# Second half's layer norm and transposes emitted inside the first half, and packed constants, in an eight-core attention and FFN kernel

**Profiler page.** One profiled execution on the slowest core, in us unless ns is written; L12 is line 12 of the kernel. 1 busy time (PEld: TensorE's weight loads), 2 busy tenths in 40 slices (PEclk: granted clock), 3 DMA queues, 4 the chain that ended last, 5 costly groups with the idle time before them and its releaser, 6 DMA issues.

```text
span 872.4 us, 8410 instructions; the slowest of 8 cores (868.6 to 872.4 us)
## 1 busy us (share of the span) xinstructions
PE 671.4 (77%) x3024; PEld 298.0 (34%) x3024; DVE 237.7 (27%) x579; ACT 225.3 (26%) x323; POOL 27.5 (3%) x55
## 2 busy tenths in 40 slices
PE   0409048899840289999999999905999999999994
PEld 0104022234310144444444444403444444444441
DVE  0001920015556521221111122272111121212223
ACT  0033074434443321111222122214221211112222
POOL 0000000000000000000000000000000000000000
PEclk9958565579995579999999999955999999999998
DMA  7999300000000314444444111110244444410111
GB/s 135 176 171 283 120 0 1 0 1 2 0 1 2 46 23 75 72 73 73 76 84 82 27 48 49 49 48 1 48 78 81 84 73 72 73 25 25 49 49 72
DMA packets 12841, 53.40 MB, mean 61 GB/s; under 512 B 1792, under 2 KB 1920, under 8 KB 12288
## 3 DMA queue, kind: packets, MB, share of 16 engines
q0 software_dynamic: 7472, 35.65, 24.4%
q1 hardware_dynamic: 5328, 17.21, 5.5%
HBM read 80.12 MB, written 8.39 MB: 101 GB/s over the span
## 4 chain that ended last, share of the span: by engine, by line
PE 66%; SPq 9%; DVE 9%; ACT 7%; issue 7%; DMA 2%; DVEq 0%; ACTq 0%
PE pg L603 20%; PE pu L611 19%; PE pf L678 10%; PE pu L678 10%; SPq L67 9%; PE pb L347 4%; DMA x<-xin 2%; ACT t1a L422 2%; ACT xw L305 2%; DVE sqd L401 2%; PE pt L564 2%; ACT t1a L394 1%; PE pb L342 1%; DVE x2t L568 1%; DVE sta L525 1%
## 5 line engine op out<-in xcount | busy, mean ns | idle before, releaser
L603 PE MATMUL pg<-x2t,wgu 128*128 128x512 bf16 x768 | 177.8, 385 | 3.1 <-DVE x2t L568 1.9
L611 PE MATMUL pu<-x2t,wgu 128*128 128x512 bf16 x768 | 173.6, 379 | 0.0
L622 ACT ACTIVATE sil<-pg,z 128x512 bf16<-128x512 f32 x96 | 65.8, 687 | 256.9 <-PE pg L603 256.9
L603 PEld LDWEIGHTS pg<-x2t,wgu 128*128 128x128 bf16 x768 | 75.7, 99 | 97.7 <-issue 12.2
L611 PEld LDWEIGHTS pu<-x2t,wgu 128*128 128x128 bf16 x768 | 75.1, 98 | 90.6
L628 DVE SCALAR_TENSOR_TENSOR xw<-sil,pu 128x512 bf16<-128x512 bf16 x64 | 44.0, 688 | 185.1 <-PE pu L611 185.1
L564 PE MATMUL pt<-idb,x2s 128*128 128x128 bf16 x128 | 16.2, 306 | 82.2 <-ACT x2s L554 69.0
L224 PE MATMUL cp<-cubb,cbtb 128*128 128x512 bf16 x128 | 33.0, 426 | 55.4 <-DMA cubb<-cuT 34.0
L464 PE MATMUL pr<-hc,zt 128*128 128x512 bf16 x256 | 62.2, 387 | 7.5 <-ACT t1a L394 6.6
L678 PE MATMUL pf<-wdtb,xw 128*128 128x512 bf16 x256 | 57.9, 379 | 2.1 <-DVE hc L628 2.1
L347 PE MATMUL pb<-l0b,xw 128*128 128x512 bf16 (+3 forms) x128 | 35.6, 437 | 29.4 <-ACT xw L305 29.4
(11 more groups left out here) (88 smaller groups left out, 460.4 us busy)
## 6 DMA issues: line engine op xcount, KB each, us to landing
wgu<-wgu POOLq DMA_DIRECT2D x48, 512.0 KB, 5.3
x<-xin SPq DMA_DIRECT2D x16, 512.0 KB, 49.5
out<-x SPq DMA_DIRECT2D x16, 512.0 KB, 2.6
wdtb<-wdt POOLq DMA_DIRECT2D x1, 6144.0 KB, 69.5
cbtb<-cbt POOLq DMA_DIRECT2D x1, 2048.0 KB, 20.0
cubb<-cuT POOLq DMA_DIRECT2D x1, 2048.0 KB, 31.7
e0ms<-e0m SPq DMA_DIRECT2D x1, 256.0 KB, 2.8
m0bs<-m0b SPq DMA_DIRECT2D x1, 128.0 KB, 2.9
```

The lines of the kernel that those rows point to most:

```text
L603: pe_g[eta][c] = op("tensor", lambda e, sl=sl, c=c, d=d: e.matmul(PG[sl][:, 512 * c:512 * c + 512], WGU[sl][:, 128 * d:128 * d + 128], X2T ...
L611: pe_u[eta][c] = op("tensor", lambda e, sl=sl, c=c, d=d: e.matmul(PU[sl][:, 512 * c:512 * c + 512], WGU[sl][:, 1024 + 128 * d:1024 + 128 * ...
L622: sc_sil[eta][c] = op("scalar", lambda e, sl=sl, c=c: e.activation(SIL[sl][:, 512 * c:512 * c + 512], PG[sl][:, 512 * c:512 * c + 512], AF ...
```

**Timings so far.**

| | before |
|---|---|
| time, median of 2 runs | 874.65 us (874.12 to 875.18) |
| profiled execution: its own time, span of its slowest core | 874.01 us, 872.4 us |
| TensorE matmul busy | 671.4 us (77%) |
| VectorE busy | 237.7 us (27%) |
| ScalarE busy | 225.3 us (26%) |
| granted TensorE clock, mean of the slowest core | 0.877 of full |
| chain that ended last | TensorE 66%, SyncE's queue 9%, VectorE 9%, ScalarE 7%, issue 7%, DMA 2% |

**Computes.**

```python
def attn(x, bind_key, unbind_key, gate, decay):
    bound = circ_conv(x, bind_key)                 # over the 1024 features
    d = sigmoid(decay)
    decay_matrix = where(t >= s, d ** (t - s), 0)  # 2048 x 2048
    hologram = einsum('ts,bsd->btd', decay_matrix, bound)
    return x + gate * circ_corr(hologram, unbind_key)

def ffn(x, w_gate, w_up, w_down):                  # int32 weights, scale 1/127
    wg, wu, wd = (w / 127.0 for w in (w_gate, w_up, w_down))   # hidden 3072
    h = silu(x @ wg.T) * (x @ wu.T)
    return h @ wd.T

x = x + layernorm(attn(layernorm(x)))
x = x + layernorm(ffn(layernorm(x)))
```

**Change tried.** Three things. (1) The five constants are packed into two tensors and loaded by three DMAs on GpSimd's queue, ahead of the weights, instead of five on SyncE's queue ahead of x. (2) ScalarE waits for the last scaling of `HC` before the evictions of the scan. (3) The FFN's layer norm statistics and its normalise-and-transpose part become functions. For half 1 the statistics are emitted in half 0 behind the matmuls of pass 6 (ahead of that pass's silu and product), and the normalise-and-transpose part in half 0 behind down tile 5. TensorE's first pass of half 1 now waits for the eviction of down tile 7. The packing on the host and the views of the packed tiles are left out here.

```diff
-    dma("sync", E0M[:], e0m[:, :], "LDC")
-    dma("sync", M0B[:], m0b[:, :], "LDC")
-    dma("sync", DECB[:], decayb[:, :], "LDC")
-    dma("sync", GATB[:], gatebi[:, :], "LDC")
-    ld_consts = dma("sync", IDB[:], idbi[:, :], "LDC")
+    dma("gpsimd", CSTF[:], cstf[:, :], "LDC")          # 128 x 514 f32
+    dma("gpsimd", CSTB[:], cstb[:, 0:512], "LDC")
+    ld_consts = dma("gpsimd", IDBT[:], cstb[:, 512:640], "LDC")
...
+    w("scalar", "DV", dv_hcg)
     for I in range(NCH):
         w("tensor", "SC", sc_x1[4 * I + 3])
...
-    for hf in range(2):
+    def emit_ln2(hf, war_dv):
         tg0 = 8 * hf
-
+        w("vector", "DV", war_dv)
         for tl in range(8):
...
-        dv_ln2 = ln_combine(tg0, 8, M1c, R2s, NB2s, fold=INV127)
+        return ln_combine(tg0, 8, M1c, R2s, NB2s, fold=INV127)
+
+    def emit_x2pipe(hf, dv_ln2, psum_sc, psum_dv, prev_pe_tr):
+        tg0 = 8 * hf
+        PT = ffps["PT"]
...
             w("scalar", "DV", dv_ln2)
-            if tl >= 2:
-                w("scalar", "PE", pe_tr[tl - 2])
+            w("scalar", "PE", pe_tr[tl - 2] if tl >= 2 else prev_pe_tr[tl - 2])
...
             if tl == 0:
-                w("tensor", "SC", prev_half_sc)
-                w("tensor", "DV", prev_half_dv)
+                w("tensor", "SC", psum_sc)
+                w("tensor", "DV", psum_dv)
...
+    for hf in range(2):
+        tg0 = 8 * hf
+
         if hf == 0:
-            pt_scope.close()
+            dv_ln2_done = emit_ln2(0, 0)
+            sc_x2, pe_tr, dv_pt = emit_x2pipe(0, dv_ln2_done, prev_half_sc, prev_half_dv,
+                                              [pe_retr[15]] * 2)
+        else:
+            sc_x2, pe_tr, dv_pt = x2pipe_B
...
         for eta in range(NH):
             sl = eta % 2
+            if hf == 1 and eta == 0:
+                w("tensor", "SC", prev_dn_sc)
...
             slot_pe[sl] = pe_u[eta][1]
+            if hf == 0 and eta == 6:
+                dv_ln2_done = emit_ln2(1, dv_ln2_done)
             for c in range(2):
                 w("scalar", "PE", pe_g[eta][c])
...
             sc_cpf[tl] = dn_stage1(tl)
+            if hf == 0 and tl == 5:
+                x2pipe_B = emit_x2pipe(1, dv_ln2_done, sc_cpf[4], 0, pe_tr)
...
-        prev_half_sc = sc_cpf[7]
-        prev_half_dv = dv_xfin[tg0 + 7]
+        prev_dn_sc = sc_cpf[7]
```

More of the change, by code:

```diff
@@ L27, in build_nc @@
     cuT = nc.dram_tensor("cuT", [128, ND * 1024], F32, kind="ExternalInput")
[L28 to L32, removed]
+    cstf = nc.dram_tensor("cstf", [128, 514], F32, kind="ExternalInput")
+    cstb = nc.dram_tensor("cstb", [128, 640], BF16, kind="ExternalInput")
     wgu = nc.dram_tensor("wgu", [NH, 128, 2048], I32, kind="ExternalInput")
@@ L87, in build_nc @@
     WDTB = sb("wdtb", [128, NH * 1024], BF16)
-    IDB = sb("idb", [128, 128], BF16)
+    IDBT = sb("idb_s", [128, 128], BF16)
     M1c = sb("m1c", [128, 16], F32)
@@ L102, in build_nc @@
     Z128 = sb("z128", [128, 1], F32)
-    DECB = sb("decb", [128, 1], F32)
-    GATB = sb("gatb", [128, 1], F32)
     SIGc = sb("sigc", [128, 1], F32)
@@ L131, in build_nc, with __init__, __getitem__ @@
     CUBB = a2sb("cubb", [128, ND * 1024], BF16)
-    E0M = a2sb("e0ms", [128, 512], F32)
-    M0B = a2sb("m0bs", [128, 512], BF16)
     L0F = a2sb("l0f", [128, 512], BF16)
-    dma("sync", E0M[:], e0m[:, :], "LDC")
-    dma("sync", M0B[:], m0b[:, :], "LDC")
-    dma("sync", DECB[:], decayb[:, :], "LDC")
-    dma("sync", GATB[:], gatebi[:, :], "LDC")
-    ld_consts = dma("sync", IDB[:], idbi[:, :], "LDC")
+    CSTF = a2sb("cstf_s", [128, 514], F32)
+    CSTB = a2sb("cstb_s", [128, 512], BF16)
+    class _CV:
+        def __init__(self, T, f0, fN):
+            self.T, self.f0, self.fN = T, f0, fN
+        def __getitem__(self, key):
+            if key == slice(None):
+                return self.T[:, self.f0:self.f0 + self.fN]
+            p, f = key
+            fs = self.f0 + (f.start or 0)
+            fe = self.f0 + (f.stop if f.stop is not None else self.fN)
+            return self.T[p, fs:fe]
+    E0M = _CV(CSTF, 0, 512)
+    DECB = _CV(CSTF, 512, 1)
+    GATB = _CV(CSTF, 513, 1)
+    M0B = _CV(CSTB, 0, 512)
+    IDB = IDBT
+    dma("gpsimd", CSTF[:], cstf[:, :], "LDC")
+    dma("gpsimd", CSTB[:], cstb[:, 0:512], "LDC")
+    ld_consts = dma("gpsimd", IDBT[:], cstb[:, 512:640], "LDC")
     for t in range(TN):
@@ L501, in build_nc @@
     ffps = {}
+    prev_dn_sc = 0
     slot_pe = [0, 0]
@@ L570, in build_nc @@
                 PT[...].rearrange("p (d t) -> p d t", d=ND)[:, :, :]), "DV")
-        if hf == 0:
-            pt_scope.close()
+        return sc_x2, pe_tr, dv_pt
+    pt_scope = ExitStack()
+    ffps["PT"] = pt_scope.enter_context(nc.psum_tensor("pt", [128, 1024], BF16))
+    pt_scope.close()
+    dv_ln2_done = 0
+    x2pipe_B = None
+    for hf in range(2):
+        tg0 = 8 * hf
+        if hf == 0:
+            dv_ln2_done = emit_ln2(0, 0)
[3 more added lines that the diff above has]
+            sc_x2, pe_tr, dv_pt = x2pipe_B
         if phases <= 4:
@@ L752 @@
     e0m = np.maximum(jj - ii, 0).astype(np.float32)
-    m0b = (jj >= ii).astype(ml_dtypes.bfloat16)
-    decayb = np.ascontiguousarray(np.broadcast_to(decay, (128, 1)).astype(np.float32))
-    gatebi = np.ascontiguousarray(np.broadcast_to(gate, (128, 1)).astype(np.float32))
-    idbi = np.eye(128, dtype=ml_dtypes.bfloat16)
+    cstf = np.ascontiguousarray(np.concatenate(
+        [e0m, np.broadcast_to(decay, (128, 1)).astype(np.float32),
+         np.broadcast_to(gate, (128, 1)).astype(np.float32)], axis=1))
+    cstb = np.ascontiguousarray(np.concatenate(
+        [(jj >= ii).astype(ml_dtypes.bfloat16), np.eye(128, dtype=ml_dtypes.bfloat16)], axis=1))
     wgt = wg.reshape(NH, 128, ND, 128).transpose(0, 3, 2, 1).reshape(NH, 128, 1024)
@@ L767 @@
             xin=np.ascontiguousarray(x[c].reshape(TN, 128, 1024).transpose(1, 0, 2).reshape(128, TN * 1024)),
-            cbt=cbt, cuT=cuT, e0m=e0m, m0b=m0b,
-            decayb=decayb, gatebi=gatebi, idbi=idbi,
+            cbt=cbt, cuT=cuT, cstf=cstf, cstb=cstb,
             wgu=wgu_h, wdt=wdt,
```

**Outcome.** New time over old: 0.9847, so faster.

| | before | after |
|---|---|---|
| time, median | 875.39 us (6 runs) | 861.78 us (861.38 to 863.8, 7 runs) |
| ratio to the kernel before, 95% interval | 1 | 0.9847 (0.9828 to 0.9865) |
| profiled execution: its own time, span of its slowest core | 874.01 us, 872.4 us | 861.35 us, 859.8 us |
| VectorE, ScalarE busy | 237.7, 225.3 us | 237.3, 227.9 us |
| granted TensorE clock, slowest core | 0.877 | 0.888 |

The account below looks back on a forecast made before the run. TensorE was taken to set the time, except at the 44.2 us seam. Left over there: 1.3 + 5.8 + 16 + 2 = 25 us, a gain of 19, plus 1 at the start; forecast 855 us, range 848 to 862.

Parts of the forecast that it names:

- The statistics hold back the product of pass 6, and pass 8 waits 5.8 us.: Half 0: statistics sit in VectorE's order between the products of passes 5 and 6; TensorE stands 5.8 us before pass 8.
- the 19.6 us of the forecast: End of pass 5 to pass 8's possible start: 0.8 + 14.9 + 1.3 + 0.5, two silus and one product; wanted after 13.8.
- one common term for the clock: TensorE clock loss after the moved work: 1 to 3 us may follow, entered in the sum as 2 us.
- one term of 1.3 us for the two: ScalarE's table loads, to square root and back to silu: 1.28 us each, 1.3 us in the 19.6 us count.
- The transposes cost 17.5 us between the down tiles, 14 if the clock is still full there; taken as 16.: Between down tiles 5 and 6: waits of 1.1 + 1.25 + 0.4 us, then 0.94 + 1.01 us a tile; 16 in the sum.
- The start gives 0 to 2 us, in the middle 1.: Kernel start: the wait for x, ending at 96.4 us, sets the order; x issued some 2 us earlier gains 0 to 2.
- The added wait of ScalarE for the scaled `HC`: Scan at the start: claimed to be over before ScalarE's first eviction; no cost was given to it.
- forecast left over 25.1 us: Of 44.2 us at the seam, 1.3 + 5.8 + 16 + 2 stay, stated as 25 us, for a gain of 19.
- seam 0.3 more: Between the halves: TensorE still waits for the last eviction, 1.1 us plus a handover, forecast as 1.3 us.
- The way in which I saw it ending within 2%: Clock falls in both new stalls, 2.8 us each, transposes stay slow: gain 14 us, time 860.6 us; within 2% had 0.36.

**Why the prediction was right, and what it mis-sized.**

The measured outcome, a gain of 13.6 us (875.39 to 861.78), comes from the seam between the halves. On the slowest core TensorE's gap from the last down matmul to the first gate matmul shrank from 41.5 to 1.6 us, and the gate block behind it, which had been 2.8 us too long, took 3.61 us instead of 6.26. Of these 44.3 us 32.5 stayed or came back, as waits, transposes and slow clock. The difference, 11.8 us, is nearly all of the 12.6 us between the spans of the slowest cores. With the transposes alone put back at the seam the kernel took 866.7 us, so that the statistics (with the packed constants) gave 8.7 of the gain and the transposes 4.9. The forecast was 855 us with a range of 848 to 862. The direction and the places were right; the time lies at the upper end of the range, 6.8 us over the middle. The outcome given the better chance, faster by over 2% (0.62), did not come; the kernel ended within 2%, which had 0.36.

- *The statistics hold back the product of pass 6, and pass 8 waits 5.8 us.* Right: 5.8 us. From the end of pass 5 (356.7 us) to the start of pass 8 (376.3) it is the 19.6 us of the forecast. What I had in one common term for the clock was too small: the gate block behind this wait alone took 5.84 us instead of 3.45, and on other cores up to 6.26. With the statistics spread over eight passes the kernel took 853.8 us, so the pair of stall and clock cost 7.9 us (7.4 by the ratios). Both table loads that I had named were there, at 371.08 and 372.69 us in ScalarE's timeline of the kernel after. The sum of the forecast had one term of 1.3 us for the two, rightly, since VectorE finishes the statistics during the second (until 373.5 us):

```profile
371.08 1.28 ACT L284 ACT_TABLE_LOAD   x1 [17.00 <-DVE ws L281]
372.37 0.30 ACT L284 ACTIVATE ws<-ws,epsc 128x8 f32<-128x8 f32 x1
372.69 1.28 ACT L651 ACT_TABLE_LOAD   x1
373.99 2.42 ACT L651 ACTIVATE sil<-pg,z 128x512 bf16<-128x512 f32 x4
```

  The Trainium skill, "ScalarE: Activation LUTs", section "What ACT_TABLE_LOAD costs", gives a load of about 1283 ns and a drain of about 1380 ns with every switch, 2.66 us together. The load agrees (1.28 us). The drain doesn't show here: ScalarE's next instruction starts 1.29 and 1.30 us after the start of the load, so the measurement decides for 1.3 us a switch.

- *The transposes cost 17.5 us between the down tiles, 14 if the clock is still full there; taken as 16.* The pessimistic number was the right one: 17.3 us. TensorE had stood for 2.6 us before the first transpose, and the clock was down from it on: from 555 to 570 us it is 0.50 of full, the 1.2 GHz level, where TensorE is busy for 8.1 of 15 us. With the transposes in twos between groups of down matmuls, in two banks, two tiles stood in the chain for 0.89 us and the kernel took 845.9 us, 15.9 less than with the full change, of which a part is a shorter wait for weights (below). So the price of this part was mostly how it was queued, one block, one PSUM bank and a half clock, and not the transposes; what each of the three cost was not measured alone.

- *A clock loss of 2 us in all.* This was the mis-sized term. The forecast took 1 to 3 us for all stalls together. On the slowest core it was 2.4 behind the statistics, 1.1 behind the transposes, 0.2 at the seam and 1.8 behind the late weights: 5.5 us.

- *The wait for weights was missing from the sum.* With the seam closed, the store of the last down tile of half 0 (512 KB) is issued at 601.6 us, right behind the weights of pass 2 (601.0); the store ahead of it has landed by 601.3. Weights and store are in flight together, and the weights land after 8.2 us instead of about 5.3. A pass is 6.9 us, so TensorE waits: 2.3 us on the slowest core, and 0.5 to 2.0 on the seven others. In the kernel before, these stores fell into the seam. When both were put off to pass 5, the wait was gone at pass 2 and came back at the next load they met (8.97 us, a wait of 3.0), and the kernel took 862.4 us; when they were put behind the last load of weights, these waits went and the kernel took 860.4 us. That is in line with the Trainium skill, "DMA: Bandwidth & Descriptors", section "Issuing engines are not separate DMA queues": DMAs of different engines run on the same 16 DMA engines and interleave.

- *The start gives 0 to 2 us, in the middle 1.* x landed 2.1 us earlier and the first gate block started 0.3 us earlier on the slowest core, 0.9 in the mean of the eight (312.58 to 311.66). With the constants put back alone the kernel took 863.2 us, and its ratio to before was 0.9847 again, so no gain of the packing shows in the whole time. The added wait of ScalarE for the scaled `HC` cost nothing in the trace: the scaling ends at 114.2 us, ScalarE's first eviction of the scan starts at 117.1.

Terms together: forecast left over 25.1 us, measured 32.5 on the slowest core (transposes 1.3 more, clock 3.5 more, weights 2.3, seam 0.3 more). The way in which I saw it ending within 2% was clock loss in both new stalls with the slow transposes, 860.6 us. The time is nearly that, but in part by luck: the clock loss in these two stalls was 3.5 us and not 5.6, and the late weights, which the forecast didn't have, brought 4.1.

**What to carry to other kernels.**

Work moved off an idle stretch into the shadow of a busy engine is hidden only if it comes in pieces shorter than the slack of the loop that it is put into: here 15 us of statistics in one pass cost 7 to 8 us, and the same work at 1.6 us a pass nothing that shows. Sizes in between were not run. The same holds of transposes on the busy engine itself: put each behind a group of matmuls, with its input made ahead and two banks for its output, so that the engine neither waits nor loses its clock. And when a gap is closed, ask which transfers used to run in it (here two stores), and what load they will now meet. A wait that a view puts down to one engine can be another's: where two conditions come within 0.5 us of each other, look at how long after each of them the engine starts in clear cases. No run has the spread statistics, the interleaved transposes and the moved stores together.

**What the runs showed of the hardware.**

- In the full change a wait of 5.4 to 5.8 us made the next 16 matmuls of 128x512 take 5.7 to 6.3 us instead of 3.45, on every core. A wait of 2.3 us did so on one core (5.21), while waits of 2.0 and 1.6 us on two others left the block at 3.61, and so did a wait of 3.0 us with the stores put off to pass 5. So a wait of 2 to 3 us sometimes costs clock and sometimes not, and the longer one isn't always the dearer.
- Eight 128x128 transposes took 1.02 us at the granted clock of 0.50; 16 of them stood between matmuls for 0.89 us at the full clock.
- A load of 512 KB of weights landed in 5.3 us by the median of the slowest core. Beside a store of 512 KB of the same core it took 6.4 to 8.2 us, beside two 7.1 to 9.0. Single loads were late without a store too: 7.82 us in the full change, on core 7.
- TensorE started 0.46 to 0.55 us after the landing of weights that it waited for, and 0.15 us after VectorE's product.
